# Sixteen tiles of an adapter feed-forward layer: the transpose of the rounded z moved from TensorE to a transposing DMA

## The chip, the core and the metric

One core of one Trainium2 chip runs the whole program. The metric is the device time of one execution in microseconds (us). The engines are TensorE (PE, with its weight loads shown apart as PEld), VectorE (DVE), ScalarE (ACT), GpSimd (POOL) and SyncE (SP), which here only issues DMAs. Each engine runs its own list of instructions in order and waits on semaphores that other engines or DMAs raise.

## The reference

The input x has 16 tiles of 128 rows by 256. Each tile has its own low-rank adapter, and the feed-forward layer has 8-bit activations and weights of -1, 0 and 1:

```
y    = x @ W.T + s[a] * (x @ A[a].T) @ B[a].T          # a = adapter of the tile
gate = quant(y) @ ternary(w_gate).T                    # 1024 columns
up   = quant(y) @ ternary(w_up).T
act  = up * relu(gate)**2
z    = act * rsqrt(mean(act**2) + 1e-6) * subln_weight
out  = x + quant(z) @ ternary(w_down).T                # 256 columns
```

quant(v) rounds each row to integers from -128 to 127, scaled by the row's largest absolute value.

## The kernel before

The tile index is t, from 0 to 15. Everything of two buffers has an index j = t % 2. The kernel is a hand-made software pipeline: each engine has a function `slot(base, n)` that lists its steps for "slot" n, each step belonging to another tile. The order of the instructions on an engine is the order in this list; nothing reorders it. `slots` writes out the first slots, runs a hardware loop (`Fori`, two slots per pass) over the middle ones, and writes out the last ones.

A tile goes through these steps. PE turns x (`turn_x`) and multiplies it by the merged adapter weight (`project`); DVE finds the largest value of the row (`largest_y`), ACT rounds it (`round_y`), PE turns it (`turn_q1`), ACT keeps it (`keep_q1`). PE makes `gate` and `up`; ACT takes the relu, ACT squares the first 384 columns and DVE multiplies them by up, DVE multiplies the other 640 columns of relu by up (`relu_times_up`), and POOL multiplies these by relu again (`times_relu`). POOL multiplies by the norm's weight (`times_norm`), ACT sums squares, DVE finds the largest value (`largest_z`) and the scale.

The part that is changed comes then. ACT writes the rounded z in 32 bits, by adding a constant (`MAGIC_H`) after which the low 16 bits of each word read as a 16-bit float of 1280 plus the integer (`round_z`). PE reads those 16 bits and turns z by eight 128x128 transposes into a bank of 16-bit floats (`turn_q2`, L794). DVE subtracts 1280 on the way out of the bank (`keep_q2`, L543; twice ACT does it). PE multiplies by the down weight in eight matmuls (`down`, L775). DVE scales and adds the residual (`finish`, L558), which raises the semaphore `s_fin`. SP waits for it and stores the tile (`store`, L212).

What stands where matters for the prediction. On PE, slot n holds `down(n-6)` between `gate(n-2)` and `up(n-2)`. On DVE, slot n holds `relu_times_up(n-1)` and right behind it `finish(n-5)`. On SP, slot n is

```
run(load_x, base, n)
run(store, base, n - 7)
if not peeled(base) or 5 <= n < TILES + 3:
    run(load_residual, base, n - 5)
```

Of the kernel before, what the change touches and what calls it, by code (L numbers as in the profile page):

```python
# [23 lines left out]
P = 128  # L24
# [11 lines left out]
def adapter_ffn(nc, x, adapter_of, cond_w, lora_a, lora_b, lora_s, w_gate, w_up, w_down, norm_w, out):  # L36
# [11 lines left out]
    with ExitStack() as ctx:  # L48
# [9 lines left out]
        def pair(name, shape, dt=F32):  # L58
# [25 lines left out]
        up_t = sb("up_t", [P, KD, I], BF16)  # L84
        down_t = sb("down_t", [P, KI, D], BF16)
        g_all = sb("g_all", [P, I])
# [13 lines left out]

        relu, ru, prod, prod_g, z_q = (pair(n, [P, I]) for n in ("relu", "ru", "prod", "prod_g", "z_q"))
        squares = pair("squares", [P, I], BF16)
        q2_t = pair("q2_t", [P, I], BF16)
        o_sb = pair("o_sb", [P, D])
# [7 lines left out]
        up_ps = pb("up_ps", [P, I])  # L112
        z_ps = pb("z_ps", [P, I], F16)
        y_ps = pb("y_ps", [P, HALF])[:, 0:D]
        o_bank = pb("o_ps", [P, HALF])
        o_ps = o_bank[:, 0:D]
        xq_bank = pb("xq_ps", [P, HALF])
# [26 lines left out]
                             "z_max_done", "z_step_done", "z_scale_done", "o_scale_done"))  # L144
        s_zq, s_zturn, s_q2, s_o, s_fin = (sem(n) for n in ("z_rounded", "z_turned", "q2_kept", "o_done", "o_final"))
        s_out = [sem(f"out_stored{n}") for n in range(2)]

        def slots(eng, slot, lag, left=0, ends_itself=False):

            peel = (lag + 3) // 2 * 2
            for n in range(peel):
                slot(0, n)
            with eng.Fori(peel // 2, (TILES - left) // 2) as i:
                for n in range(2):
                    slot(i * 2, n)
            for n in range(TILES - left, TILES + (0 if ends_itself else lag)):
                slot(0, n)  # L160
# [23 lines left out]
        def _(sp):  # L184
# [36 lines left out]
            slots(sp, slot, 7)  # L221
            for n in range(2):
# [3 lines left out]
        def _(pool):  # L226
# [3 lines left out]
                                    pattern=[[-1, P]], channel_multiplier=1).then_inc(s_ident, 1)  # L230
            nc.gpsimd.memset(ones[:], 1.0).then_inc(s_ones, 1)
            nc.gpsimd.memset(half[:], 0.5).then_inc(s_half, 1)

# [59 lines left out]

            slots(pool, slot, 1, left=2)

        @block.scalar
        def _(act):
# [30 lines left out]
            def round_z(base, t, j):  # L328

                act.wait_ge(s_zscale, base + (t + 1))  # L330
                act.wait_ge(s_pg, base + (t + 1))
                if later(base, t - 2):
                    act.wait_ge(s_zturn, base + (t - 1))
                nc.scalar.activation(z_q[j][:], prod_g[j][:], ACT.Identity, bias=MAGIC_H,  # L334
                                     scale=z_scale[j][:]).then_inc(s_zq, 1)

            def keep_q2(base, t, j):

                act.wait_ge(s_zturn, t + 1)
                act.wait_ge(s_q2, t)  # L340
                act.wait_ge(s_o, t - 1)
                nc.scalar.activation(q2_t[j][:], z_ps[:], ACT.Identity, bias=-HALF_BIAS).then_inc(s_q2, 1)

# [40 lines left out]
            def slot(base, n):  # L384
                run(keep_x, base, n)
                run(round_y, base, n - 1)
                run(relu_gate, base, n - 2)
                run(square_of_floor, base, n - 3)
                if not is_last(base, n - 2):
                    run(square_relu, base, n - 2)  # L390
                run(keep_q1, base, n - 1)
                run(sum_squares, base, n - 3)
                if is_last(base, n - 2):
                    run(square_relu, base, n - 2)
                if is_last(base, n - 3):
                    keep_q2(base, n - 5, (n - 5) % 2)
                if not is_last(base, n - 4):
                    run(round_z, base, n - 4)
                else:
                    keep_q2(base, n - 5, (n - 5) % 2)  # L400
                if peeled(base) and n == 0:
                    sum_abs(2)

            slots(act, slot, 4)

        @block.vector
        def _(dve):
# [106 lines left out]
            def round_last_z(base, t, j):  # L514
# [3 lines left out]
                dve.wait_ge(s_zq, t)  # L518
                dve.wait_ge(s_zturn, t - 1)
                nc.vector.tensor_scalar(z_q[j][:], prod_g[j][:], z_scale[j][:], MAGIC_H, ALU.mult, ALU.add).then_inc(s_zq, 1)  # L520

# [15 lines left out]

            def keep_q2(base, t, j):

                dve.wait_ge(s_zturn, base + (t + 1))  # L540
                if later(base, t - 2):
# [3 lines left out]
            def finish(base, t, j, o_ps=o_ps):  # L545

# [9 lines left out]
                if later(base, t - 2) and not is_last(base, t):  # L556
                    dve.wait_ge(s_out[j], 8 * base + 8 * (t - j))
                nc.vector.scalar_tensor_tensor(result[:], o_ps, o_scale[j][:], residual[:], ALU.mult, ALU.add).then_inc(s_fin, 1)  # L558

            def weights(n):  # L560
# [8 lines left out]
                if n == 2:  # L569
                    keep(4, [(down_t[:, h * (KI // 2):(h + 1) * (KI // 2), :].rearrange("p b o -> p (b o)"), ps[:])  # L570
                             for h, ps in enumerate((o_bank, z_ps))])

            def slot(base, n):
                run(largest_y, base, n)
                run(keep_q2, base, n - 5)
                run(step_y, base, n)
# [18 lines left out]

            slots(dve, slot, 5, ends_itself=True)

# [4 lines left out]

            def finish_apart(base, t, j):

                finish(base, t, j, y_ps)


            ending(keep_q2, 4)
            ending(inverse_cube, 0)
# [7 lines left out]
            ending(finish, 4)  # L617
            ending(keep_q2, 3)
            ending(square_of_norm, 1)
# [14 lines left out]
            ending(finish, 2)  # L634
            ending(keep_q2, 0)
            ending(inverse_norm, 0)
            ending(scale_out, 1)
            ending(finish_apart, 1)
            ending(scale_out, 0)
# [3 lines left out]
        def _(pe):  # L643
# [116 lines left out]
            def down(base, t, j):  # L760

                pe.wait_ge(s_q2, base + (t + 1))
                if peeled(base) and t == 0:
                    pe.wait_ge(s_fkept, 6)
                ps = o_ps
                if peeled(base) and t == TILES - 2:

                    ps = y_ps
                    pe.wait_ge(s_yq, TILES)
                elif is_last(base, t):  # L770
# [13 lines left out]

            def turn_q2(base, t, j):

                pe.wait_ge(s_zq, base + (t + 1))
                if peeled(base) and t == 0:
                    pe.wait_ge(s_fkept, 6)
                if later(base, t - 1):  # L790
                    pe.wait_ge(s_q2, base + t)
                as_half = z_q[j][:].bitcast(F16).rearrange("p (i two) -> p i two", two=2)
                for b in range(KI):
                    last = nc.tensor.transpose(z_ps[:, b * P:(b + 1) * P], as_half[:, b * P:(b + 1) * P, 0], ident_h[:])  # L794
                last.then_inc(s_zturn, 1)

            def turn_down():

                pe.wait_ge(s_rnd[2], 1)
                for h, ps in enumerate((o_bank, z_ps)):  # L800
                    for b in range(KI // 2):
# [30 lines left out]
            def slot(base, n):  # L832
# [6 lines left out]
                if peeled(base) and n == 3:  # L839
                    turn_down()  # L840
                if is_last(base, n - 5):
                    run(turn_q2, base, n - 5)
# [4 lines left out]
                if not is_last(base, n - 5):  # L847
                    run(turn_q2, base, n - 5)
                if not peeled(base):
                    return  # L850
                if TILES < n < TILES + 4:
                    stay_fast()

            slots(pe, slot, 6)

# [19 lines left out]
```

## Time and profile before

| | us |
|---|---|
| median of 3 runs (108.46 to 108.58) | 108.55 |
| the profiled execution | 108.38 |
| its span in the trace | 106.6 |
| what lies around the span in the profiled execution | 1.78 |
| PE / DVE / ACT / POOL busy | 92.5 / 88.9 / 83.8 / 83.9 |

The span runs from the first to the last instruction in the trace. The first 34 us prepare the weights and fill the pipeline; from then until about 95 us one tile follows another; the rest empties the pipeline. In the timeline's rows the columns are the start in us, the duration in us, the engine, the line of the kernel, the operation, what it writes and reads, and how many instructions the row merges; SPq is SP's own list, where a DMA row's duration is the time that issuing it took.

### The profile page before, as it was taken

What the parts mean: (1) busy time and instruction counts of PE and PEld (TensorE: products, weight loads), DVE (VectorE), ACT (ScalarE), POOL (GpSimd) and SP (SyncE); (2) the same over time, 40 slices, a digit from 0 to 9 for tenths busy, and PEclk for the clock granted to TensorE, in tenths of its full rate; (3) what the DMA queues carried; (4) which work ended last, traced back from release to release, by engine and by line L of the source; (5) the groups of instructions that cost most, each with busy time, mean ns of one, the idle gap of its engine ahead of it and who ended that gap; (6) DMA issues with size and microseconds to landing.
All of it is one profiled execution on the core that took longest, in us unless ns stands there. A gap on an engine that the chain in (4) does not pass through costs nothing.

```text
span 106.6 us, 2732 instructions
## 1 busy us (share of the span) xinstructions
PE 92.5 (87%) x668; PEld 63.1 (59%) x669; DVE 88.9 (83%) x249; ACT 83.8 (79%) x153; POOL 83.9 (79%) x70
## 2 busy tenths in 40 slices
PE   4988698899977999999899989999999988775890
PEld 4965677756643665666465746556565644564860
DVE  1028379958999999999899999999999999999881
ACT  1324487375999999999999899989998989999600
POOL 3392393897999999999898989898898989968200
PEclk9999999999999999999999999999999999999999
DMA  0999993011141001322323140504131130311112
GB/s 8 181 322 334 394 410 123 6 49 50 48 101 52 0 6 49 102 69 79 106 51 110 37 127 20 148 12 136 48 99 57 42 98 0 98 53 45 55 52 98
DMA packets 11771, 10.34 MB, mean 97 GB/s; under 512 B 3058, under 2 KB 11378, under 8 KB 11762
## 3 DMA queue, kind: packets, MB, share of 16 engines
q1 hardware_dynamic: 11472, 10.10, 30.4%
q10 hardware_dynamic: 290, 0.14, 0.6%
q8 instruction: 4, 0.07, 0.2%
q14 instruction: 5, 0.04, 0.1%
HBM read 8.13 MB, written 2.10 MB: 96 GB/s over the span
## 4 chain that ended last, share of the span: by engine, by line
DVE 37%; issue 21%; PE 18%; ACT 8%; DMA 6%; DVEq 5%; SPq 2%; ACTq 0%
DVE z_max L497 12%; DMA gate_raw<-in_L_ffn_w_gate 6%; DVE y_max L443 4%; PE y_ps L757 4%; ACT relu L364 3%; DVE o_sb L558 3%; PE up_ps L732 3%; DVE q_t L543 2%; DVE o_scale L536 2%; PE o_ps L775 2%; ACT gate_rounded L307 2%; PE gate_ps L689 2%; PE up_ps L689 2%; DVE z_scale L512 2%; PE gate_ps L720 2%
## 5 line engine op out<-in xcount | busy, mean ns | idle before, releaser
L270 POOL TENSOR_TENSOR prod_g<-prod,g_all 128x1024 f32<-128x1024 f32 x16 | 37.9, 2367 | 1.7 <-DVE prod L483 0.6
L278 POOL TENSOR_TENSOR prod<-ru,relu 128x640 f32<-128x640 f32 x15 | 23.1, 1543 | 0.9 <-DVE ru L491 0.5
L775 PE MATMUL o_ps<-down_t,q_t 128*128 128x256 bf16 x120 | 15.7, 274 | 4.7 <-DVE q_t L543 3.3
L497 DVE TENSOR_REDUCE z_max<-prod_g 128x1 f32<-128x1024 f32 x16 | 19.4, 1212 | 0.0
L334 ACT ACTIVATE z_q<-prod_g,z_scale 128x1024 f32<-128x1024 f32 x15 | 17.3, 1152 | 2.2 <-DVE z_scale L512 2.2
L732 PE MATMUL up_ps<-up_t,q_t 128*128 128x512 bf16 x64 | 16.4, 378 | 2.2 <-DVE prod L483 2.2
L775 PEld LDWEIGHTS o_ps<-down_t,q_t 128*128 128x128 bf16 x120 | 10.6, 98 | 11.8 <-DVE q_t L543 6.2
L757 PE MATMUL y_ps<-w_eff,x_t 128*128 x64 | 17.3, 393 | 0.2 <-DVE w_eff L431 0.2
L372 ACT ACTIVATE squares<-prod 128x1024 bf16<-128x1024 f32 x16 | 17.0, 1063 | 0.2 <-DVE prod L483 0.2
L364 ACT ACTIVATE relu<-gate_ps 128x1024 f32<-128x1024 f32 x16 | 16.5, 1029 | 0.1
L720 PE MATMUL gate_ps<-gate_t,q_t 128*128 128x512 bf16 x64 | 16.4, 379 | 0.0
L491 DVE TENSOR_TENSOR ru<-relu,up_ps 128x640 f32<-128x640 f32 x15 | 12.3, 821 | 1.3 <-PE up_ps L732 1.2
L757 PEld LDWEIGHTS y_ps<-w_eff,x_t 128*128 128x128 f32 x64 | 11.0, 190 | 1.5 <-issue 0.5
L286 POOL TENSOR_TENSOR norm<-norm_sq,half 128x1 f32<-128x1 f32 x16 | 8.8, 547 | 3.0 <-DVE norm_sq L473 3.0
L732 PEld LDWEIGHTS up_ps<-up_t,q_t 128*128 128x128 bf16 x64 | 5.2, 96 | 9.3 <-issue 5.4
L794 PE MATMUL z_ps<-ident_h,z_q 128*128 128x128 f16 x128 | 9.8, 219 | 0.4 <-DVE z_q L520 0.4
L794 PEld LDWEIGHTS z_ps<-ident_h,z_q 128*128 128x128 f16 x128 | 8.3, 98 | 2.6 <-DVE z_q L520 0.6
L543 DVE TENSOR_SCALAR q_t<-z_ps 128x1024 bf16<-128x1024 f16 x14 | 9.5, 681 | 0.3 <-PE z_ps L794 0.3
L483 DVE TENSOR_TENSOR prod<-ru,up_ps 128x384 f32<-128x384 f32 (+1 forms) x16 | 9.5, 594 | 0.2
L326 ACT ACTIVATE ru<-relu 128x384 f32<-128x384 f32 (+1 forms) x16 | 9.0, 565 | 0.0
L356 ACT ACTIVATE y_q<-y_ps,y_inv 128x256 f32<-128x256 f32 x16 | 7.8, 486 | 1.5 <-DVE y_inv L457 1.3
L720 PEld LDWEIGHTS gate_ps<-gate_t,q_t 128*128 128x128 bf16 x64 | 6.1, 98 | 4.2 <-ACT q_t L317 0.2
(86 smaller groups left out, 154.2 us busy)
## 6 DMA issues: line engine op xcount, KB each, us to landing
x_in<-in_x SPq DMA_DIRECT2D x16, 128.0 KB, 2.0
out<-o_sb SPq DMA_DIRECT2D x15, 128.0 KB, 1.7
x_res<-in_x SPq DMA_DIRECT2D x14, 128.0 KB, 2.1
gate_raw<-in_L_ffn_w_gate SPq DMA_DIRECT2D x1, 1024.0 KB, 5.9
up_raw<-in_L_ffn_w_up SPq DMA_DIRECT2D x1, 1024.0 KB, 8.1
down_raw<-in_L_ffn_w_down SPq DMA_DIRECT2D x1, 1024.0 KB, 9.0
g_all<-in_L_ffn_subln_weight SPq DMA_DIRECT2D x1, 512.0 KB, 9.8
w_raw<-in_L_cond_W SPq DMA_DIRECT2D x1, 256.0 KB, 4.1
```

The source lines that it names most:

```text
L270: nc.gpsimd.tensor_tensor(prod_g[j][:], prod[j][:], g_all[:], ALU.mult).then_inc(s_pg, 1)
L278: nc.gpsimd.tensor_tensor(prod[j][:, SQ:I], ru[j][:, SQ:I], relu[j][:, SQ:I], ALU.mult).then_inc(s_prodg, 1)
L334: nc.scalar.activation(z_q[j][:], prod_g[j][:], ACT.Identity, bias=MAGIC_H, scale=z_scale[j][:]).then_inc(s_zq, 1)
L364: nc.scalar.activation(relu[j][:], gate_ps[:], ACT.Relu).then_inc(s_relu, 1)
L372: nc.scalar.activation(squares[j][:], prod[j][:], ACT.Square, scale=SHRINK, accum_out=sum_sq[j][:]).then_inc(s_sq, 1)
L491: nc.vector.tensor_tensor(ru[j][:, SQ:I], relu[j][:, SQ:I], up_ps[:, SQ:I], ALU.mult).then_inc(s_ru, 1)
L497: nc.vector.tensor_reduce(z_max[j][:], prod_g[j][:], AX.X, ALU.max, apply_absolute_value=True).then_inc(s_zmax, 1)
L720: last = nc.tensor.matmul(gate_ps[:, HALF * h:HALF * (h + 1)], q1_t[j][:, k, :], gate_t[:, k, HALF * h:HALF * (h + 1)], start=(k == 0), st ...
L732: last = nc.tensor.matmul(up_ps[:, HALF * h:HALF * (h + 1)], q1_t[j][:, k, :], up_t[:, k, HALF * h:HALF * (h + 1)], start=(k == 0), stop=( ...
L757: last = nc.tensor.matmul(y_ps, x_t[j][:, k, :], w, start=(k == 0), stop=(k == KD - 1))
L775: last = nc.tensor.matmul(ps, q2_t[j][:, b * P:(b + 1) * P], down_t[:, b, :], start=(b == 0), stop=(b == KI - 1))
L794: last = nc.tensor.transpose(z_ps[:, b * P:(b + 1) * P], as_half[:, b * P:(b + 1) * P, 0], ident_h[:])
```

## The change

ACT (and DVE for the last tile) now write the rounded z directly as a 16-bit float of 1280 plus the integer. SP issues one transposing DMA per tile, from `z_q` to `q2_t` (`turn_z`), in place of PE's eight transposes and DVE's (or ACT's) subtraction. The 1280 is now inside the multiplied operand, so `down` begins with one more matmul: `less` (a 128x128 tile of -10) by `corr` (the column sums of the down weight, made once by `correction`, copied by DVE). `down` alternates between two PSUM banks, since the bank of the turned z is free. The hardware loops are gone: `slots` writes all slots out. GpSimd sets two more 128x128 constants at the start.

```diff
+            def turn_z(base, t, j):
+                sp.wait_ge(s_zq, t + 1)
+                if t >= 2:
+                    sp.wait_ge(s_o, t - 1)
+                sp.dma_start_transpose(q2_t[j][:], z_q[j][:]).then_inc(s_q2[j], 16)
...
                 run(store, base, n - 7)
                 if not peeled(base) or 5 <= n < TILES + 3:
                     run(load_residual, base, n - 5)
-            slots(sp, slot, 7)
+                run(turn_z, base, n - 6)
+            slots(slot, 7)
...
-            def keep_q2(base, t, j):
-                dve.wait_ge(s_zturn, base + (t + 1))
-                if later(base, t - 2):
-                    dve.wait_ge(s_o, base + (t - 1))
-                nc.vector.tensor_scalar(q2_t[j][:], z_ps[:], HALF_BIAS, None, ALU.subtract).then_inc(s_q2, 1)
...
             def down(base, t, j):
-                pe.wait_ge(s_q2, base + (t + 1))
...
+                if t == 0:
+                    pe.wait_ge(s_corrk, 1)
+                if t >= 2:
                     pe.wait_ge(s_fin, t - 1)
-                elif later(base, t - 1):
-                    pe.wait_ge(s_fin, base + t)
+                nc.tensor.matmul(o_ps[j], less[:], corr[:], start=True, stop=False)
+                pe.wait_ge(s_q2[j], 8 * (t - j) + 16)
                 for b in range(KI):
-                    last = nc.tensor.matmul(ps, q2_t[j][:, b * P:(b + 1) * P], down_t[:, b, :],
-                                            start=(b == 0), stop=(b == KI - 1))
+                    last = nc.tensor.matmul(o_ps[j], q2_t[j][:, b, :], down_t[:, b, :], start=False, stop=(b == KI - 1))
                 last.then_inc(s_o, 1)
...
+            def correction():
+                pe.wait_ge(s_fkept, 6)
+                pe.wait_ge(s_ones, 3)
                 for b in range(KI):
-                    last = nc.tensor.transpose(z_ps[:, b * P:(b + 1) * P], as_half[:, b * P:(b + 1) * P, 0], ident_h[:])
-                last.then_inc(s_zturn, 1)
+                    last = nc.tensor.matmul(corr_ps, ones_h[:], down_t[:, b, :], start=(b == 0), stop=(b == KI - 1))
+                last.then_inc(s_corr, 1)
```

On SP, this is what stood in slots 7 and 8 and the loads ahead of them (x_in is a tile's input, x_res the same rows as residual, o_sb the finished tile; behind "waits" stand the names of the semaphores, o_final being `s_fin`):

```order
L192 DMA x_in1<-in_x 128x256 [waits x_turned]
L212 DMA out_0<-o_sb0 128x256 [waits o_final]
L207 DMA x_res0<-in_x 128x256 [waits o_final]
L192 DMA x_in0<-in_x 128x256 [waits x_turned]
L212 DMA out_0<-o_sb1 128x256 [waits o_final]
L207 DMA x_res1<-in_x 128x256 [waits o_final]
```

And this is what stands there now (z_q is the rounded z, q2_t the turned one):

```order
L193 DMA x_in1<-in_x 128x256 [waits x_turned]
L213 DMA out_0<-o_sb0 128x256 [waits o_final]
L208 DMA x_res0<-in_x 128x256 [waits o_final]
L220 DMA_TRANSPOSE q2_t1<-z_q1 128x8x128 [waits z_rounded]
L193 DMA x_in0<-in_x 128x256 [waits x_turned]
L213 DMA out_0<-o_sb1 128x256 [waits o_final]
L208 DMA x_res1<-in_x 128x256 [waits o_final]
L220 DMA_TRANSPOSE q2_t0<-z_q0 128x8x128 [waits o_done,z_rounded]
```

The transpose of tile t stands behind the store of tile t-1 and the residual's load for tile t+1.

On PE, this stood before in slot 7 around `down` of tile 1, from the transposes that end slot 6 (q1_t and q2_t are the turned y and the turned z):

```order
L794 MATMUL z_ps<-ident_h,z_q1 128x128 [waits q2_kept,z_rounded]
L794 MATMUL z_ps<-ident_h,z_q1 128x128 x7
...
L720 MATMUL gate_ps<-gate_t,q1_t1 128x512 x3
L775 MATMUL o_ps<-down_t,q2_t1 128x256 [waits o_final,q2_kept]
L775 MATMUL o_ps<-down_t,q2_t1 128x256 x7
L732 MATMUL up_ps<-up_t,q1_t1 128x512 [waits prod_done_by_vector,ru_done]
```

And this stands there now (the bank named z_ps is the second bank of down):

```order
L707 MATMUL gate_ps<-gate_t,q1_t1 128x512 x3
L753 MATMUL z_ps<-corr,less 128x256
L756 MATMUL z_ps<-down_t,q2_t1 128x256 [waits q2_turned1]
L756 MATMUL z_ps<-down_t,q2_t1 128x256 x7
L719 MATMUL up_ps<-up_t,q1_t1 128x512 [waits prod_done_by_vector,ru_done]
L719 MATMUL up_ps<-up_t,q1_t1 128x512 x3
L732 MATMUL xq_ps<-ident_h,y_q0 128x128 [waits x_t_kept,q1_kept,y_rounded]
```

The matmuls of down now wait for the DMA (q2_turned1), and `up` of a tile four further on stands behind them as before; the eight transposes at the slot's end are gone.

On DVE, this stood before around `finish` of tile 1 (ru is what `relu_times_up` writes, o_sb what `finish` writes):

```order
L491 TENSOR_TENSOR ru1<-relu1,up_ps 128x640 [waits prod_done_by_gpsimd,up_done,relu_done]
L558 SCALAR_TENSOR_TENSOR o_sb1<-o_ps,o_scale1,x_res1 128x256 [waits x_res_loaded1,o_scale_done,o_done]
L512 RECIPROCAL z_scale1<-z_step1 128x1 [waits z_rounded,z_step_done]
L443 TENSOR_REDUCE y_max1<-y_ps 128x1 [waits y_step_done,y_done]
L543 TENSOR_SCALAR q2_t0<-z_ps 128x1024 [waits o_done,z_turned]
L450 TENSOR_SCALAR y_step1<-y_max1 128x1 [waits y_inv_done,y_max_done]
```

And this stands there now:

```order
L491 TENSOR_TENSOR ru1<-relu1,up_ps 128x640 [waits prod_done_by_gpsimd,up_done,relu_done]
L551 SCALAR_TENSOR_TENSOR o_sb1<-z_ps,o_scale1,x_res1 128x256 [waits x_res_loaded1,o_scale_done,o_done]
L512 RECIPROCAL z_scale1<-z_step1 128x1 [waits z_rounded,z_step_done]
L443 TENSOR_REDUCE y_max1<-y_ps 128x1 [waits y_step_done,y_done]
L450 TENSOR_SCALAR y_step1<-y_max1 128x1 [waits y_inv_done,y_max_done]
```

`finish` still stands behind `relu_times_up`, which waits for `up`; between y_max and y_step the subtraction of 1280 is gone.

## Rows read from the trace of the kernel before

**Rows 1.** The page: span, busy time by engine, share of the last chain by engine.
```profile
span 106.6 us, 2732 instructions
PE 92.5 (87%) x668; PEld 63.1 (59%) x669; DVE 88.9 (83%) x249; ACT 83.8 (79%) x153; POOL 83.9 (79%) x70
...
DVE 37%; issue 21%; PE 18%; ACT 8%; DMA 6%; DVEq 5%; SPq 2%; ACTq 0%
```

**Rows 2.** Windows of two tiles each: length, busy us of each engine, granted clock, DMA.
```profile
55.50:65.30 9.80, 9.28 (x68) 5.84 (x66) 9.46 (x29) 9.28 (x19) 8.92 (x7) 1.00 0.26 80
65.30:75.10 9.80, 9.19 (x67) 5.80 (x65) 9.47 (x29) 9.28 (x19) 8.93 (x7) 1.00 0.27 80
```

**Rows 3.** Groups by line: steps removed, and POOL's three per tile; busy, mean ns | idle.
```profile
L794 PE MATMUL z_ps<-ident_h,z_q 128*128 128x128 f16 x128 | 9.8, 219 | 0.4 <-DVE z_q L520 0.4
L543 DVE TENSOR_SCALAR q_t<-z_ps 128x1024 bf16<-128x1024 f16 x14 | 9.5, 681 | 0.3 <-PE z_ps L794 0.3
L270 POOL TENSOR_TENSOR prod_g<-prod,g_all 128x1024 f32<-128x1024 f32 x16 | 37.9, 2367 | 1.7 <-DVE prod L483 0.6
L278 POOL TENSOR_TENSOR prod<-ru,relu 128x640 f32<-128x640 f32 x15 | 23.1, 1543 | 0.9 <-DVE ru L491 0.5
L286 POOL TENSOR_TENSOR norm<-norm_sq,half 128x1 f32<-128x1 f32 x16 | 8.8, 547 | 3.0 <-DVE norm_sq L473 3.0
```

**Rows 4.** Timeline, 42 to 48 us: one round from down to the next DMAs.
```profile
42.35 1.05 PE L775 MATMUL o_ps<-down_t,q_t 128*128 128x256 bf16 x8
...
43.41 1.02 PE L732 MATMUL up_ps<-up_t,q_t 128*128 128x512 bf16 x4
...
44.91 0.82 DVE L491 TENSOR_TENSOR ru<-relu,up_ps 128x640 f32<-128x640 f32 x1
...
45.65 0.48 DVE L558 SCALAR_TENSOR_TENSOR o_sb<-o_ps,o_scale,x_res 128x256 f32<-128x256 f32 x1
...
46.16 0.34 SPq L212 DMA_DIRECT2D out<-o_sb  x1
...
46.44 0.68 DVE L543 TENSOR_SCALAR q_t<-z_ps 128x1024 bf16<-128x1024 f16 x1
46.54 0.43 SPq L207 DMA_DIRECT2D x_res<-in_x  x1
47.02 0.45 SPq L192 DMA_DIRECT2D x_in<-in_x  x1
...
47.25 0.94 PE L775 MATMUL o_ps<-down_t,q_t 128*128 128x256 bf16 x7 [0.25 <-DVE q_t L543]
```

**Rows 5.** DMA issues by line: count, KB each, median us from issue to landing.
```profile
x_in<-in_x SPq DMA_DIRECT2D x16, 128.0 KB, 2.0
out<-o_sb SPq DMA_DIRECT2D x15, 128.0 KB, 1.7
...
gate_raw<-in_L_ffn_w_gate SPq DMA_DIRECT2D x1, 1024.0 KB, 5.9
...
b_raw<-in_L_cond_Bm SPq DMA_DIRECT2D x2, 64.0 KB, 3.5
```

**Rows 6.** The page's DMA queue: packets, MB, share of 16 engines' span.
```profile
q1 hardware_dynamic: 11472, 10.10, 30.4%
```

**Rows 7.** Timeline, 26 to 31 us: the place where correction is inserted.
```profile
26.67 1.03 PE L732 MATMUL up_ps<-up_t,q_t 128*128 128x512 bf16 x4
...
27.64 1.08 PE L757 MATMUL y_ps<-w_eff,x_t 128*128 x4
27.80 0.82 DVE L491 TENSOR_TENSOR ru<-relu,up_ps 128x640 f32<-128x640 f32 x1
...
28.78 1.03 PE L720 MATMUL gate_ps<-gate_t,q_t 128*128 128x512 bf16 x4
...
30.05 1.02 ACT L364 ACTIVATE relu<-gate_ps 128x1024 f32<-128x1024 f32 x1
```

**Rows 8.** Timeline, 32 to 41 us: the first rounded z, its finish.
```profile
32.86 1.15 ACT L334 ACTIVATE z_q<-prod_g,z_scale 128x1024 f32<-128x1024 f32 x1
...
40.83 0.48 DVE L558 SCALAR_TENSOR_TENSOR o_sb<-o_ps,o_scale,x_res 128x256 f32<-128x256 f32 x1
```

**Rows 9.** Timeline, 102 to 105 us: the last down, finish and store.
```profile
102.88 1.05 PE L775 MATMUL o_ps<-down_t,q_t 128*128 128x256 bf16 x8
...
103.97 0.48 DVE L558 SCALAR_TENSOR_TENSOR o_last<-o_ps,o_scale,x_in 128x256 f32<-128x256 f32 x1
104.48 0.33 SPq L212 DMA_DIRECT2D out<-o_last  x1
```

**Rows 10.** The page's slices of the span: PE busy tenths and granted clock.
```profile
PE   4988698899977999999899989999999988775890
...
PEclk9999999999999999999999999999999999999999
```

More of the change, by code:

```diff
@@ L99, in adapter_ffn @@
         q1_t = pair("q1_t", [P, KD, P], BF16)
-        relu, ru, prod, prod_g, z_q = (pair(n, [P, I]) for n in ("relu", "ru", "prod", "prod_g", "z_q"))
+        relu, ru, prod, prod_g = (pair(n, [P, I]) for n in ("relu", "ru", "prod", "prod_g"))
+        z_q = pair("z_q", [P, I], F16)
+        less = sb("less", [P, P], F16)
+        ones_h = sb("ones_h", [P, P], F16)
+        corr = sb("corr", [P, D], F16)
         squares = pair("squares", [P, I], BF16)
-        q2_t = pair("q2_t", [P, I], BF16)
+        q2_t = pair("q2_t", [P, KI, P], F16)
         o_sb = pair("o_sb", [P, D])
@@ L144, in adapter_ffn, with slots @@
                              "z_max_done", "z_step_done", "z_scale_done", "o_scale_done"))
-        s_zq, s_zturn, s_q2, s_o, s_fin = (sem(n) for n in ("z_rounded", "z_turned", "q2_kept", "o_done", "o_final"))
+        s_zq, s_o, s_fin, s_corr, s_corrk = (
+            sem(n) for n in ("z_rounded", "o_done", "o_final", "corr_done", "corr_kept"))
+        s_q2 = [sem(f"q2_turned{n}") for n in range(2)]
         s_out = [sem(f"out_stored{n}") for n in range(2)]
[L148 to L159, printed above, removed]
+        def slots(slot, lag, ends_itself=False):
+            for n in range(TILES + (0 if ends_itself else lag)):
                 slot(0, n)
@@ L231, in _ @@
             nc.gpsimd.memset(ones[:], 1.0).then_inc(s_ones, 1)
+            nc.gpsimd.memset(ones_h[:], 1.0).then_inc(s_ones, 1)
+            nc.gpsimd.memset(less[:], -HALF_BIAS / P).then_inc(s_ones, 1)
             nc.gpsimd.memset(half[:], 0.5).then_inc(s_half, 1)
@@ L292, in slot @@
                 run(norm_root, base, n - 1)
-            slots(pool, slot, 1, left=2)
+            slots(slot, 1)
         @block.scalar
@@ L331, in round_z @@
                 act.wait_ge(s_pg, base + (t + 1))
-                if later(base, t - 2):
-                    act.wait_ge(s_zturn, base + (t - 1))
-                nc.scalar.activation(z_q[j][:], prod_g[j][:], ACT.Identity, bias=MAGIC_H,
+                if t >= 2:
+                    act.wait_ge(s_q2[j], 8 * (t - j))
+                nc.scalar.activation(z_q[j][:], prod_g[j][:], ACT.Identity, bias=HALF_BIAS,
                                      scale=z_scale[j][:]).then_inc(s_zq, 1)
-            def keep_q2(base, t, j):
[L339 to L342, printed above, removed]
             def keep_x(base, t, j):
@@ L394, in slot @@
                     run(square_relu, base, n - 2)
-                if is_last(base, n - 3):
-                    keep_q2(base, n - 5, (n - 5) % 2)
                 if not is_last(base, n - 4):
                     run(round_z, base, n - 4)
-                else:
-                    keep_q2(base, n - 5, (n - 5) % 2)
                 if peeled(base) and n == 0:
                     sum_abs(2)
-            slots(act, slot, 4)
+            slots(slot, 4)
         @block.vector
@@ L536, in scale_out, with finish @@
                 nc.vector.tensor_scalar(o_scale[j][:], z_step[j][:], norm_inv[j][:], down_c[:], ALU.mult, ALU.mult).then_inc(s_os, 1)
-            def keep_q2(base, t, j):
-                dve.wait_ge(s_zturn, base + (t + 1))
-                if later(base, t - 2):
-                    dve.wait_ge(s_o, base + (t - 1))
-                nc.vector.tensor_scalar(q2_t[j][:], z_ps[:], HALF_BIAS, None, ALU.subtract).then_inc(s_q2, 1)
-            def finish(base, t, j, o_ps=o_ps):
+            def finish(base, t, j):
                 dve.wait_ge(s_o, base + (t + 1))
@@ L557, in finish @@
                     dve.wait_ge(s_out[j], 8 * base + 8 * (t - j))
[L558 removed]
+                nc.vector.scalar_tensor_tensor(result[:], o_ps[j], o_scale[j][:], residual[:], ALU.mult, ALU.add).then_inc(s_fin, 1)
             def weights(n):
@@ L570, in weights @@
                     keep(4, [(down_t[:, h * (KI // 2):(h + 1) * (KI // 2), :].rearrange("p b o -> p (b o)"), ps[:])
-                             for h, ps in enumerate((o_bank, z_ps))])
+                             for h, ps in enumerate((o_bank, z_bank))])
+                if n == 3:
+                    dve.wait_ge(s_corr, 1)
+                    nc.vector.tensor_copy(corr[:], corr_ps).then_inc(s_corrk, 1)
             def slot(base, n):
                 run(largest_y, base, n)
-                run(keep_q2, base, n - 5)
                 run(step_y, base, n)
@@ L594, in slot @@
                 run(inverse_step_z, base, n - 3)
-            slots(dve, slot, 5, ends_itself=True)
+            slots(slot, 5, ends_itself=True)
             def ending(step, back):
@@ L634, in _ @@
             ending(finish, 2)
-            ending(keep_q2, 0)
             ending(inverse_norm, 0)
             ending(scale_out, 1)
-            ending(finish_apart, 1)
+            ending(finish, 1)
             ending(scale_out, 0)
@@ L783, in stay_fast @@
                     nc.tensor.transpose(gate_ps.bitcast(F16)[:, 0:P], ident_h[:], ident_h[:])
[L785 to L792, printed above, removed]
+            def correction():
+                pe.wait_ge(s_fkept, 6)
+                pe.wait_ge(s_ones, 3)
                 for b in range(KI):
-                    last = nc.tensor.transpose(z_ps[:, b * P:(b + 1) * P], as_half[:, b * P:(b + 1) * P, 0], ident_h[:])
-                last.then_inc(s_zturn, 1)
+                    last = nc.tensor.matmul(corr_ps, ones_h[:], down_t[:, b, :], start=(b == 0), stop=(b == KI - 1))
+                last.then_inc(s_corr, 1)
             def turn_down():
                 pe.wait_ge(s_rnd[2], 1)
-                for h, ps in enumerate((o_bank, z_ps)):
+                for h, ps in enumerate((o_bank, z_bank)):
                     for b in range(KI // 2):
@@ L846, in slot @@
                 run(lambda base, t, j: project(base, t, j, adapter), base, n)
[L847 to L850, printed above, removed]
+                if n == 3:
+                    correction()
                 if TILES < n < TILES + 4:
                     stay_fast()
-            slots(pe, slot, 6)
+            slots(slot, 6)
 _INS = ["x", "itok_B_0_6", "L0_cond_W", "L0_cond_A", "L0_cond_Bm", "L0_cond_scalings", "L0_ffn_w_gate", "L0_ffn_w_up",
```

25 lines of the change are left out of this document (7 added, 18 removed).

## The prediction

> **What bounds the kernel now.** I read the page first: all four engines are busy for 79 to 87% of the span, and DVE has the largest share of the chain that ended last [rows 1]. The windows say more than these averages: while tiles follow one another, two tiles take 9.8 us, 4.9 us each, and DVE is busy for 9.46 us of the 9.8, above PE, ACT and POOL; TensorE's granted clock is 1.00 [rows 2]. So DVE's own list sets the pace in that stretch, with PE, ACT and POOL close behind. The timeline shows the second thing to know: what comes after `finish` of a tile on other engines, above all on SP [rows 4].
>
> **What is removed.** DVE loses L543, 0.68 us per tile, and PE eight transposes, about 0.61 us of pipelined time per tile [rows 3]. If nothing else changed, POOL would be the next bound with 2.37 + 1.54 + 0.55 = 4.46 us per tile [rows 3], so no more than some 0.44 us per tile is to be had. The loops written out, the second bank for down and 16-bit stores of ACT, whose 128x1024 pass costs the same columns, touch no term of that size; I take them at nothing, covered by the waits that follow below.
>
> **What is added, and the loop that it closes.** The order on SP decides. The transpose of tile t stands behind the store of tile t-1, and the store waits for `finish` of t-1. `finish` of t-1 needs `down` of t-1, and that now waits for the transpose of t-1. So the transposes can't run ahead, however early z is rounded: each one starts only when the tile before is finished. One turn of this loop, from the end of one `finish` to the end of the next, has these parts:
>
> 1. SP: `finish` ends at 45.65 + 0.48 = 46.13; the store, the residual's load and then a third DMA are issued, the third starting at 47.02 [rows 4]. The transpose takes the place of that third one: 0.89 us.
> 2. T, the transpose from issue to landing: not in the trace; see below.
> 3. PE woken: the wait for L543 (46.44 + 0.68 = 47.12) let L775 start at 47.25 [rows 4]: 0.13 us.
> 4. `down`: from its start at 42.35 to the start of `up` at 43.41 [rows 4]: 1.06 us. The added matmul by `corr` stands ahead of the wait and is hidden by it.
> 5. `up` of a tile four further on: 1.02 us [rows 4]. It is on the path because DVE's list has `relu_times_up` of that tile ahead of `finish`.
> 6. DVE woken by `up`: 27.80 - (26.67 + 1.03) = 0.10 us [rows 7].
> 7. `relu_times_up` and `finish`: 44.91 to 45.65 + 0.48 [rows 4]: 1.22 us.
>
> The turn is 0.89 + 0.13 + 1.06 + 1.02 + 0.10 + 1.22 = 4.42 us plus T. The pace is the longer of 4.9 and 4.42 + T. No transfer in the trace lands in under 1.7 us [rows 5], so the loop is the longer one whatever T is within the rows. The other work (DVE's largest values, POOL, ACT, PE's gate, q1 and y) fits beside SP and T in each turn, as no engine has as much as 6 us of work per tile [rows 2].
>
> **T.** The transposing DMA moves 256 KB from SBUF to SBUF. Bounds: between x_in (128 KB, 2.0 us) and gate_raw (1024 KB, 5.9 us) [rows 5] each further 128 KB costs 3.9 / 7 = 0.56 us, so a plain copy of 256 KB would land in 2.6 us: the lower end. The upper end is gate_raw's own 5.9 us, four times the bytes. In between count pieces. If a transpose moves rows of 128 values (256 bytes), there are 1024 of them. The queue's 11472 packets took 30.4% of 16 engines' 106.6 us [rows 1, 6], 45 ns each, so 1024 on 16 engines take 2.9 us; added to what x_in's 2.0 us holds beyond its own 128 pieces (0.36 us), that is 4.5 us. The row with the same number of pieces, b_raw (128 x 8 pieces of 64 bytes each time), landed in 3.5 us [rows 5]. I take the middle of these two, T = 4.0 us.
>
> The Trainium skill (Advanced Engine Details and Errata, X-Bar Transpose) says that on this chip transposing DMAs are as fast as regular ones, 350 to 400 GB/s. No row here shows one; by that, T would be an estimated 2.4 us (x_in's 2.0 with its 0.35 us of bytes at 375 GB/s replaced by 0.70), and the sum below 136.
>
> **The start.** `correction` puts eight 128x256 matmuls (1.06 us as in part 4) behind `project` in PE's slot 3, which ended at 28.72. That moves gate of the next tile, which ended at 29.81; ACT took it up at 30.05 [rows 7], 0.24 us later, so 0.8 us reach the first rounded z (DVE's copy of the column sums, of `finish`'s size, falls into the same delay). That z ended at 32.86 + 1.15 = 34.01 [rows 8]; with 0.1 us for SP to wake, the first transpose starts at 34.9 and the first `finish` ends 0.13 + 1.06 + 1.02 + 0.10 + 1.22 = 3.53 us after it lands: 38.4 + T. Before it was 41.3 [rows 8]; at T = 4.0 it is 42.4.
>
> **The middle.** `finish` of tiles 1 to 10 follow with full turns: 10 x (4.42 + T).
>
> **The end.** For tiles 11 to 15 no `up` stands between `down` and `finish`. From `down` to `finish` it is 102.88 to 103.97, plus 0.48 [rows 9]: with waking 0.13 + 1.09 + 0.48 = 1.70. Two of the five still have store and load ahead (0.89), three have the store only (46.54 - 46.13 = 0.41 [rows 4]): 5 x 1.70 + 2 x 0.89 + 3 x 0.41 + 5T = 11.5 + 5T. From the end of the last `finish` (104.45) the span lasts 2.15 us [rows 1, 9], as before.
>
> **Sum.** Span 38.4 + T + 44.2 + 10T + 11.5 + 5T + 2.15 = 96.25 + 16T. Around the profiled span lie 1.78 us, and the median of the runs is 0.17 us above that execution: 98.2 + 16T. With T = 4.0, 162.2; I predict 162 us. T counts sixteen times, so it carries the uncertainty: 139.8 at 2.6, 192.6 at 5.9.
>
> **The rivals.**
>
> *The transpose is as quick as a plain copy.* T of 2.4 to 3.0 gives 137 to 146 us. For it: bytes alone would allow it. Against it: b_raw's many small pieces took 3.5 us with a quarter of the bytes [rows 5].
>
> *TensorE's clock falls.* A turn of 8.4 us holds under 5 us of PE work, and PE stands still for over 3 us in one piece in each. In the trace the granted clock is full in all 40 slices, but PE is busy in nearly all of them too, no slice but the very last under four tenths [rows 10], so it shows nothing of such gaps. At the lower of the two levels `down` and `up` would take up to twice as long: 10 x 2.08 + 5 x 1.06 = 26 us more, 188 us; if it falls in part of the turns only, some 170 to 180. The Trainium skill (TensorE: Matmul & The Clock Gate, Part 1) says that the engine is throttled by default and activity releases it; by that, long waits for a DMA speak for this rival.
>
> *The transpose is slower than its pieces.* If pieces are smaller or go out one after another, T is over 5, and the time over 178 us; at 5.9, 192.6.
>
> *Faster than before.* This needs 4.42 + T under 4.9, that is T under 0.48 us, and then POOL's 4.46 us per tile would be the pace: ten turns x 0.44 less, about 104 us. The point from which it decides is T = 0.48; the quickest row is 1.7 [rows 5]. That the loop is not closed, so that transposes overlap, would be the other way to it, but SP's list shows the store ahead of each transpose.
>
> **Chances.** The forecast, T from 3.0 to 5.0 at full clock, 146 to 178 us: 0.52. Plain copy's speed: 0.15. Clock fallen in part or wholly: 0.18. T above 5: 0.13. Faster: 0.01, and no change 0.01. The range reaches from 138 (T = 2.5) to 200 (T = 4.8 at the lower clock, or 6.3 at the full one), which leaves out the ends of the rivals, less than 2 in 10. About 0.2% is what a measurement of this kernel can tell from no change; slower by more than that has 0.98, as every case but the last two ends there.
>
> **What would show it.** The transposes start about 0.9 us after each `finish`, never two in flight. PE's largest wait is at the down matmuls, released by the DMA into q2_t; SP's is the store's wait for `finish`. The turn is 8.4 us in the middle and some 6.5 at the end; busy shares of DVE, ACT and POOL fall to about half or two thirds. The first `finish` ends near 42. I am wrong in T if the turn differs while the 4.42 us besides it hold, wrong in the loop if a transpose starts ahead of the `finish` before it, and wrong in the clock if down's eight matmuls take about 2 us.

## The result, and the profile after

| | before | after |
|---|---|---|
| median of the runs, us | 108.56 | 165.08 (164.02 to 165.72) |
| ratio to before, 95% interval | | 1.5155 (1.5083 to 1.5226) |
| the profiled execution, us | 108.38 | 165.72 |
| its span, us | 106.6 | 164.0 |

The time lies 3 us above the forecast of 162. Medians here and below take in all executions, while the ratios leave out those that were over 1.5% slower than the fastest of their kernel. The page of the changed kernel begins like this (span, busy time, granted clock by slice, the DMA queue, the last chain by engine and its first groups by line):

```profile
span 164.0 us, 2310 instructions
PE 107.5 (66%) x564; PEld 69.3 (42%) x564; DVE 83.7 (51%) x236; ACT 81.8 (50%) x151; POOL 83.7 (51%) x72
...
PEclk9999999999955879598769969955999586785555
...
q1 hardware_dynamic: 28368, 14.29, 34.8%
...
DMA 34%; PE 34%; ACT 13%; issue 6%; SPq 5%; DVE 5%; ACTq 0%; DVEq 0%
```

Against [rows 1] the other engines do about the work they did, in half as much again of time. DVE had 37% of the chain and has 5%; the DMA and PE have a third each. The clock was full in every slice [rows 10] and now falls from the twelfth slice on (each slice is 4.1 us), where PE first stands still for a transpose. PE's busy time grew from 92.5 to 107.5 us with 104 fewer matmuls counted: it works at the lower clock for part of the time.

Who waited for whom, longest first (us in total, times, longest; the two rows above these are ACT's and POOL's waits of 42 and 41 us in the same turns):

```profile
...
DVE ru L491 <- PE up_ps L719: 41.3, 11, 5.9
PEld z_ps L756 <- DMA q_t<-z_q: 27.1, 8, 4.3
PEld o_ps L756 <- DMA q_t<-z_q: 25.7, 7, 4.9
PE z_ps L756 <- DMA q_t<-z_q: 23.9, 8, 3.9
PE o_ps L756 <- DMA q_t<-z_q: 23.1, 7, 4.5
```

PE waits for the DMA ahead of `down`, 47 us in total (PEld's rows are the same waits), and DVE waits for `up` behind it, 41 us. This is one full turn of the loop in the timeline at full clock:

```profile
96.21 0.48 DVE L551 SCALAR_TENSOR_TENSOR o_sb<-o_ps,o_scale,x_res 128x256 f32<-128x256 f32 x1
...
96.72 0.34 SPq L213 DMA_DIRECT2D out<-o_sb  x1
...
97.11 0.43 SPq L208 DMA_DIRECT2D x_res<-in_x  x1
...
97.64 1.23 SPq L220 DMA_TRANSPOSE q_t<-z_q  x1
...
100.93 1.05 PE L756 MATMUL z_ps<-down_t,q_t 128*128 128x256 f16 x8 [2.52 <-DMA q_t<-z_q]
101.82 1.03 PE L719 MATMUL up_ps<-up_t,q_t 128*128 128x512 bf16 x4
...
102.94 0.82 DVE L491 TENSOR_TENSOR ru<-relu,up_ps 128x640 f32<-128x640 f32 x1 [2.38 <-PE up_ps L719]
...
103.68 0.48 DVE L551 SCALAR_TENSOR_TENSOR o_sb<-z_ps,o_scale,x_res 128x256 f32<-128x256 f32 x1
```

`finish` ends at 96.69, the store, the residual's load and the transpose go out one behind the other, `down` starts 3.29 us after the transpose's issue, then `up`, `relu_times_up` and `finish` at 104.16: 7.47 us. The next turn, from the same timeline, is one of the slowest:

```profile
104.18 0.34 SPq L213 DMA_DIRECT2D out<-o_sb  x1
...
104.57 1.63 SPq L208 DMA_DIRECT2D x_res<-in_x  x1
...
106.29 1.23 SPq L220 DMA_TRANSPOSE q_t<-z_q  x1
...
109.59 1.89 PE L756 MATMUL o_ps<-down_t,q_t 128*128 128x256 f16 x8 [4.53 <-DMA q_t<-z_q]
...
111.28 1.91 PE L719 MATMUL up_ps<-up_t,q_t 128*128 128x512 bf16 x4
...
114.02 0.48 DVE L551 SCALAR_TENSOR_TENSOR o_sb<-o_ps,o_scale,x_res 128x256 f32<-128x256 f32 x1
```

It takes 10.34 us. Issuing the residual's load lasts 1.63 us instead of 0.43, so the transpose goes out later, PE stands still for 4.53 us instead of 2.52, and `down` and `up` take 1.89 and 1.91 us instead of 1.05 and 1.03: the clock has fallen. The same two rows of [rows 4] were 1.05 and 1.02.

DMA issues by line (count, KB where the view has them, median us from issue to landing), to be read against [rows 5]; the last one is the transpose, which lands 3.2 us after its issue starts:

```profile
out<-o_sb SPq DMA_DIRECT2D x15, 128.0 KB, 1.7
x_res<-in_x SPq DMA_DIRECT2D x14, 128.0 KB, 2.3
...
q_t<-z_q SPq DMA_TRANSPOSE x16, 3.2
```

### The profile page after: what moved, and what is told of

The parts are those of the page before. It is cut to its first block, busy times and chain, and to the rows that moved or that the text cites. A ratio compares the mean times of both kernels' runs of the same rounds, so it can differ in the third digit from the quotient of the medians.

```text
span 164.0 us, 2310 instructions
## 1 busy us (share of the span) xinstructions
PE 107.5 (66%) x564; PEld 69.3 (42%) x564; DVE 83.7 (51%) x236; ACT 81.8 (50%) x151; POOL 83.7 (51%) x72
## 3 DMA queue, kind: packets, MB, share of 16 engines
q1 hardware_dynamic: 28368, 14.29, 34.8%
## 4 chain that ended last, share of the span: by engine, by line
DMA 34%; PE 34%; ACT 13%; issue 6%; SPq 5%; DVE 5%; ACTq 0%; DVEq 0%
DMA q_t<-z_q 31%; PE up_ps L719 10%; PE z_ps L756 7%; PE o_ps L756 6%; ACT squares L376 5%; DMA gate_raw<-in_L_ffn_w_gate 4%; ACT z_q L345 3%; PE y_ps L744 3%; SPq L208 2%; DVE o_sb L551 2%; PE gate_ps L707 2%; PE xq_ps L732 1%; SPq L213 1%; ACT gate_rounded L318 1%; ACT relu L368 1%
## 5 line engine op out<-in xcount | busy, mean ns | idle before, releaser
L756 PE MATMUL z_ps<-down_t,q_t 128*128 128x256 f16 x64 | 12.0, 350 | 23.9 <-DMA q_t<-z_q 23.9
L328 ACT ACTIVATE q_t<-xq_ps 128x256 bf16<-128x256 f16 x16 | 6.2, 384 | 41.8 <-PE xq_ps L732 41.8
L756 PE MATMUL o_ps<-down_t,q_t 128*128 128x256 f16 x64 | 11.6, 343 | 23.1 <-DMA q_t<-z_q 23.1
L719 PE MATMUL up_ps<-up_t,q_t 128*128 128x512 bf16 x64 | 23.6, 508 | 0.5 <-DVE prod L483 0.5
L744 PE MATMUL y_ps<-w_eff,x_t 128*128 x64 | 21.1, 460 | 0.3 <-DVE w_eff L431 0.2
L756 PEld LDWEIGHTS z_ps<-down_t,q_t 128*128 128x128 f16 x64 | 6.9, 118 | 28.8 <-DMA q_t<-z_q 27.1
L756 PEld LDWEIGHTS o_ps<-down_t,q_t 128*128 128x128 f16 x64 | 7.0, 118 | 27.5 <-DMA q_t<-z_q 25.7
L345 ACT ACTIVATE z_q<-prod_g,z_scale 128x1024 f16<-128x1024 f32 x15 | 17.1, 1142 | 1.6 <-DMA q_t<-z_q 1.6
L744 PEld LDWEIGHTS y_ps<-w_eff,x_t 128*128 128x128 f32 x64 | 13.6, 235 | 2.3 <-issue 0.7
L719 PEld LDWEIGHTS up_ps<-up_t,q_t 128*128 128x128 bf16 x64 | 7.5, 121 | 8.3 <-issue 5.2
```

What stands on the lines that cost most here:

```text
L719: last = nc.tensor.matmul(up_ps[:, HALF * h:HALF * (h + 1)], q1_t[j][:, k, :], up_t[:, k, HALF * h:HALF * (h + 1)], start=(k == 0), stop=( ...
L744: last = nc.tensor.matmul(y_ps, x_t[j][:, k, :], w, start=(k == 0), stop=(k == KD - 1))
L756: last = nc.tensor.matmul(o_ps[j], q2_t[j][:, b, :], down_t[:, b, :], start=False, stop=(b == KI - 1))
```

## The experiments

All times are compared with the kernel before, run on the same chip as the experiment. The first theory is that of the prediction: SP's order closes a loop from `finish` of one tile over the transpose to `finish` of the next, and the turn of this loop is the pace. Its rivals: the transposing DMA itself is too slow for the pipeline, wherever it stands; the lower clock is the cause; or writing out the loops costs something.

### The transpose ahead of the store

```diff
+                run(turn_z, base, n - 6)
                 run(store, base, n - 7)
...
-                run(turn_z, base, n - 6)
```

> In SP's slot the transpose stands ahead of the store of the tile before it, all else as in the changed kernel. Theory (the store ahead of the transpose closes a loop through finish): a transpose then waits only for the finish two tiles back, a round of 1.4 (SP) + 3.2 (transpose) + 3.5 (down to finish) = 8.1 us holds two tiles, under the 4.9 us per tile of before; about 108 us, between 104 and 115, with the granted clock back at 1.00 in the middle. Rival (the transposing DMA itself, or PE at the lower clock, sets the pace): 140 us or more.

Measured: 108.47 us, 0.9967 of before (0.9931 to 1.0003). The whole loss is gone by moving one line. It puts the transpose ahead of the residual's load too, and in slot n that load waits for the same `finish`, of tile n-7, as the store does (`load_residual` waits for `s_fin` to reach n-6, as `store` does). Either of the two ahead of the transpose would close the loop; no run moves one of them alone. Windows as in [rows 2]:

```profile
55.50:65.30 9.80, 9.14 (x54) 5.66 (x56) 9.43 (x31) 9.80 (x20) 9.80 (x8) 1.00 0.63 148
65.30:75.10 9.80, 9.06 (x56) 5.88 (x56) 9.45 (x31) 9.80 (x21) 9.62 (x8) 1.00 0.62 149
```

POOL and ACT are busy nearly without a gap, and the clock is full. The stores of SP show the pace, two of them with the transpose between them from the timeline:

```profile
64.88 0.35 SPq L213 DMA_DIRECT2D out<-o_sb  x1
...
66.55 1.23 SPq L220 DMA_TRANSPOSE q_t<-z_q  x1
...
69.35 0.35 SPq L213 DMA_DIRECT2D out<-o_sb  x1
```

That is 4.47 us per tile, near the 4.46 us that POOL's three instructions take [rows 3] and below the 4.9 of before. So the removed work on DVE does bring what it could, 0.4 us per tile. The two ends give it back: the first `finish` ends at 42.09 instead of 41.31, the ten middle turns take 45.28 us instead of 49.14, and from there to the last `finish` it is 16.53 us instead of 14.00. The rival that the transposing DMA or the clock is the limit in itself is out.

### up ahead of down

```diff
-                run(down, base, n - 6)
                 run(up, base, n - 2)
+                run(down, base, n - 6)
```

> The changed kernel with up ahead of down in PE's slot. Theory (up and then relu_times_up stand between down and finish in each turn): both leave the loop, 1.0 to 1.9 us of up and 0.84 of relu_times_up per turn, ten turns: 136 to 147 us. Rival (up is hidden, the transpose alone makes the turn): 163 to 168 us.

Measured: 137.75 us, 1.2613 of before (1.2518 to 1.2708). With `up` and `relu_times_up` off the loop its turns take 5.8 to 6.1 us for the most part instead of 7.5 to 10.3. Two `finish` in a row from the timeline, 5.75 us apart:

```profile
91.19 0.48 DVE L551 SCALAR_TENSOR_TENSOR o_sb<-o_ps,o_scale,x_res 128x256 f32<-128x256 f32 x1 [0.87 <-PE o_ps L756]
...
95.86 1.05 PE L756 MATMUL z_ps<-down_t,q_t 128*128 128x256 f16 x8 [0.80 <-DMA q_t<-z_q]
...
96.94 0.48 DVE L551 SCALAR_TENSOR_TENSOR o_sb<-z_ps,o_scale,x_res 128x256 f32<-128x256 f32 x1 [0.69 <-PE z_ps L756]
```

That `up` of another tile stood between `down` and `finish` was thus part of the price, as the prediction's parts 5 to 7 had it.

### Keeping PE at work

PE first waits for the `finish` of the tile before, and then multiplies into that tile's bank, whose values have been read, while the transpose is on its way. The result of these matmuls is not used.

```diff
                 nc.tensor.matmul(o_ps[j], less[:], corr[:], start=True, stop=False)
+                if t >= 1:
+                    pe.wait_ge(s_fin, t)
+                for n in range(32):
+                    nc.tensor.matmul(o_ps[1 - j][:, 0:P], ident_h[:], ones_h[:], start=True, stop=True)
                 pe.wait_ge(s_q2[j], 8 * (t - j) + 16)
```

> The changed kernel with 32 extra 128x128 matmuls (into the bank of the other tile's down, whose values are already read) ahead of each wait for a transpose. Theory (the lower granted clock lengthens down and up, which are on the loop): down and up take 1.06 and 1.02 us in all turns and the time falls by about 15 us to about 150. Rival (the clock costs nothing, as PE's extra time is hidden by the transpose): 163 to 168 us.

Measured: 160.79 us, 1.474 of before (1.4656 to 1.4824): a gain, but 4 us instead of 15. The turns say why. Five of the ten middle turns took 7.41 to 7.46 us, with `down` to `finish` at 3.22 us, so the clock does lengthen the loop. Four others had an issue of the residual's load of 1.25 to 1.80 us, and in two of these the clock fell after it. In the tenth the transpose itself took 2.13 us to issue instead of 1.23, and the clock fell as well. The packets of the queue that loads instructions rose to 9 from 5, and one of them fell into each of the five windows with a long issue. The next run has the same PE time in fewer instructions.

```diff
-                for n in range(32):
-                    nc.tensor.matmul(o_ps[1 - j][:, 0:P], ident_h[:], ones_h[:], start=True, stop=True)
+                for n in range(9):
+                    nc.tensor.matmul((z_bank, o_bank)[j][:], ident_h[:], down_t[:, 0:2, :].rearrange("p b o -> p (b o)"),
+                                     start=True, stop=True)
```

> As the run with 32 extra matmuls, but with 9 matmuls of 512 columns in their place: the same PE time in a quarter of the instructions. Theory (that run kept its gain in the turns without a load of instructions, 7.4 us each, and lost it to four loads of instructions that delayed SP's DMAs by 1 to 1.4 us and let the clock fall again): with fewer loads more turns at 7.4 to 7.5 us, 150 to 155 us. Rival (the long issues on SP come from something else, every second turn): 159 to 163 us again.

Measured: 154.04 us, 1.417 of before (1.409 to 1.425). Nine of the ten middle turns took 7.4 to 7.9 us, and only one had a long issue (1.95 us). The clock is full in nearly all of the 40 slices:

```profile
PEclk9999999999999999999999999999999999997899
```

From the timeline, one of these turns, where `down` takes 1.05 us and the nine filling matmuls (L757) end ahead of the transpose:

```profile
99.48 2.10 PE L757 MATMUL z_ps<-down_t,ident_h 128*128 128x512 f16 x9
...
99.68 1.23 SPq L220 DMA_TRANSPOSE q_t<-z_q  x1
...
103.07 1.05 PE L761 MATMUL o_ps<-down_t,q_t 128*128 128x256 f16 x8 [1.48 <-DMA q_t<-z_q]
```

The changed kernel thus paid an estimated 10 us for the lower clock: 165 against 154, of which about 1 us is one long issue less. What goes with the long issues shows in the DMA queues. Around the 1.72 us issue of the changed kernel at 70.18,

```profile
q1 hardware_dynamic: 140, 0.13, 19.2%
q8 instruction: 1, 0.02, 3.9%
```

a packet of the instruction queue q8 is there. So it is in all eight windows around the long issues of these turns (two of the changed kernel, five of the first filling run, one of the second), and in none of four windows around ordinary ones (0.43 us). In the run with `up` first, the four such packets after the start (near 41, 64, 89 and 114 us) fell where SP was issuing nothing, and no plain issue on the loop was long. That the load holds up SP's issue is the reading that fits; it is not shown, as no run changed the loads of instructions alone.

### Two half transposes

```diff
-                sp.dma_start_transpose(q2_t[j][:], z_q[j][:]).then_inc(s_q2[j], 16)
+                for h in range(2):
+                    sp.dma_start_transpose(q2_t[j][:, h * (KI // 2):(h + 1) * (KI // 2), :],
+                                           z_q[j][:, h * HALF:(h + 1) * HALF]).then_inc(s_q2[j], 16)
```

(and the waits on `s_q2` count twice as far)

> The changed kernel with each transpose issued as two of 512 columns. If SP's 1.23 us of issuing go with the number of pieces, each half is issued in about 0.65 us, the second lands about when the whole one did, T stays at 3.2 to 3.4 us and the time at 163 to 168. If issuing is a fixed cost of the operation, each half takes 1.2 us, T becomes 4.4 us and the time some 180 us.

Measured: 170.93 us in one run, between the two times expected. The line's own view (issue time min/median/max in ns, then landing):

```profile
L221 SPq DMA_TRANSPOSE q_t<-z_q x32: 1194/1262/1572, 34.6 to 162.1; - x32
...
DMA to landing us min/median/max: 2.4/2.5/3.5
```

Half the columns take as long to issue (1.26 against 1.23 us), but land 0.7 us sooner after it (2.5 against 3.2). From the first issue to `down` it is now 3.8 us in most turns against 3.3. By these two sizes T is an estimated fixed part of 1.8 us, with 1.2 us of issuing in it, and 0.7 us per 512 columns. The second expectation had the fixed issue right and the landing of the second half 0.6 us too late.

### Only the loops

The kernel before with `slots` of the changed one, so with all loops written out:

```diff
-            peel = (lag + 3) // 2 * 2
-            for n in range(peel):
-                slot(0, n)
-            with eng.Fori(peel // 2, (TILES - left) // 2) as i:
-                for n in range(2):
-                    slot(i * 2, n)
-            for n in range(TILES - left, TILES + (0 if ends_itself else lag)):
+            for n in range(TILES + (0 if ends_itself else lag)):
                 slot(0, n)
```

> The kernel before with its hardware loops written out and nothing else changed. Theory (the loops' bookkeeping is hidden): within 0.5 us of before. Rival (the loops cost time on DVE, as the idle pieces called issue in the chain stand there): 1 to 3 us less.

Measured: 108.49 us, 0.9967 of before (0.9931 to 1.0002): the loops are worth nothing that this measurement tells, as the theory had it.

### Versions that beat both

The order of the first experiment gains 0.4 us per tile and loses it at both ends. At the end the last tile's z has nobody's work to hide behind; its transpose starts at 99.24, after a store that waits for `finish`, and `down` starts at 102.34. The next version turns this one tile on PE again, and ACT and DVE copy one half each out of the bank:

```diff
+                if not is_last(base, n - 6):
+                    run(turn_z, base, n - 6)
...
+            def turn_last_z():
+                t = TILES - 1
+                pe.wait_ge(s_zq, t + 1)
+                for h in range(2):
+                    bank = gate_ps[:, HALF * h:HALF * (h + 1)].bitcast(F16)
+                    for b in range(KI // 2):
+                        at = (h * (KI // 2) + b) * P
+                        last = nc.tensor.transpose(bank[:, b * P:(b + 1) * P], z_q[t % 2][:, at:at + P], ident_h[:])
+                    last.then_inc(s_zturn, 1)
```

> The order with the transpose ahead of the store, and the last tile's z turned by PE into the bank of gate and copied by ACT and DVE in halves, with no DMA. Theory (at the end the transpose of the last tile is in nobody's shadow, 3.1 us plus 0.9 us of waiting for the store on SP): the last finish comes about 2.5 us earlier, 105.5 to 106.5 us. Rival (the end is set by something else): 108 us again.

Measured: 106.33 us, 0.978 of before (0.9739 to 0.9822). The last `finish` starts at 101.46 in its timeline, against 103.42 in the first experiment. Then the column sums, which delay the first z, were moved from PE's slot 3 to slot 5:

> As the run with the last tile on PE, with the column sums made in slot 5 instead of slot 3. Theory (the eight matmuls delay the first rounded z by 0.8 us): the first store starts 0.3 to 0.8 us earlier and the time falls by as much. Rival (PE's slot 5 is as full, or POOL sets the pace by then): no difference.

```diff
-                if n == 3:
+                if n == 5:
                     correction()
...
-                if n == 3:
+                if n == 5:
                     dve.wait_ge(s_corr, 1)
```

Measured: 108.86 us, and by the ratio 0.993 of before (0.9886 to 0.9973), worse than the version it came from. The timeline around the first `down`:

```profile
34.11 1.33 SPq L220 DMA_TRANSPOSE q_t<-z_q  x1
...
36.10 1.04 PE L792 MATMUL z_ps<-down_t,ones_h 128*128 128x256 f16 x8
...
39.95 0.42 DVE L572 CAST corr<-z_ps 128x256 f16<-128x256 f32 x1
...
40.42 0.39 PE L761 MATMUL o_ps<-corr,less 128*128 128x256 f16 x1 [2.21 <-DVE corr L572]
40.61 1.91 PE L767 MATMUL o_ps<-down_t,q_t 128*128 128x256 f16 x8
```

The first transpose did start 0.8 us earlier (34.11 against 34.92), but DVE's copy of the sums stood behind its largest value and scale of another tile, 2.8 us after the sums were made; PE waited 2.21 us, and the clock fell. The next version makes the sums in slot 4, and the version with slot 3 runs once more beside it:

> As the run with the last tile on PE, with the column sums made in slot 4. Theory (in slot 5 DVE's copy of the sums stood behind its largest value and scale, so the first down waited 2.2 us for it and the clock fell; in slot 4 the copy is done well ahead of the first down): the first transpose starts at 34.1 to 34.9 and down of tile 0 does not wait for the copy, 0 to 0.8 us below the run with the sums in slot 3, which runs beside it. Rival (the copy is late in slot 4 as well): 1 to 3 us above it.

> The run with the last tile on PE and the sums in slot 3 once more, on the same chip as the run with the sums in slot 4: 106 to 106.7 us, 0.975 to 0.985 of the kernel before.

Measured on one chip: 105.53 us with the sums in slot 4, 0.9703 of before (0.9667 to 0.9739), and 106.42 us with them in slot 3, 0.9764 (0.9722 to 0.9805). In slot 4 the copy is in time, and `down` of the first tile waits for the transpose alone:

```profile
35.38 0.41 DVE L572 CAST corr<-z_ps 128x256 f16<-128x256 f32 x1
...
37.52 0.27 PE L761 MATMUL o_ps<-corr,less 128*128 128x256 f16 x1
37.57 0.81 PEld L767 LDWEIGHTS o_ps<-down_t,q_t 128*128 128x128 f16 x8 [0.17 <-DMA q_t<-z_q]
```

This is the best version found, 3% below the kernel before. The gain of slot 4 over slot 3 is 0.7 us by the ratios (0.9 by the medians). That is near what the prediction had taken for the delay (0.8), but the two intervals overlap, so the gain is not shown beyond doubt.

## Why the prediction came out, point by point

The mechanism holds: the first experiment takes away the loop, and the loss with it. That the size came so close is luck: T was sized too long, `down` to `finish` too short, and the two errors nearly cancel (-0.72 and +0.77 us per turn). What is left is mostly SP's 0.30 us per turn, 3 us in ten turns. Means of the ten middle turns, each read from the timeline as above:

| part of the turn | predicted | measured |
|---|---|---|
| end of `finish` to the transpose's issue | 0.89 | 1.19 |
| issue to `down` (T and waking) | 4.13 | 3.41 |
| `down` to the end of `finish` | 3.40 | 4.17 |
| turn | 8.42 | 8.77 |

*SP.* In eight of the ten turns 0.89 to 0.96 us, as predicted; in two 2.1 and 2.2, with the long issue of the residual's load. That was not foreseen. The prediction named the store as what ties a transpose to the `finish` before it; the residual's load ahead of it waits for the same `finish`.

*T.* The step that sized T between 3.5 and 4.5 us missed: it landed in 3.2 us (3.0 to 4.2). The count of pieces was near, as the queue had 28368 - 11472 = 16896 more packets, 1056 per transpose. Their price was not. The queue's time rose from 30.4% of 16 x 106.6 us [rows 6] to 34.8% of 16 x 164.0, by 395 us, which is 23 ns per packet where I had taken 45, the mean of the whole queue before. Its packets were of 880 bytes in the mean (10.10 MB in 11472), those of the transposes of about 250 (4.19 MB more in 16896). With 23 ns the same working gives, after the fact, 1.64 + 1.54 = 3.2 us. b_raw, the other bound, was the better neighbour with 3.5 us; taking the middle of the two led away from it. The Trainium skill's rule that transposing DMAs are as fast as regular ones (Advanced Engine Details and Errata, X-Bar Transpose) is not borne out here for a single one: 3.2 us, where the estimate by it was 2.4. Of these 3.2 us, 1.2 are issuing, against 0.34 to 0.43 for a plain DMA.

*down to finish.* The forecast's full clock failed. The 3.40 us hold in the two turns at full clock (3.22 and 3.23), but the clock fell in at least a part of the eight others, to 4.9 us at worst: 1.89 us for `down` and 1.91 for `up`. By the prediction's own sign, `down` at about 2 us, it was wrong in the clock. What happened was the second rival, which I gave 0.18, and not the forecast's own case, which had 0.52. With T = 4.0 it would have ended at 170 to 180; with the real T the forecast without it would have ended near 98.2 + 16 x 3.2 = 149. Keeping PE at work brought 154. The Trainium skill (TensorE: Matmul & The Clock Gate, Part 1) has the engine throttled by default and released by activity; the rows agree, since the added matmuls took the mean granted clock of the execution from 0.83 to 0.99.

*Start.* The first transpose started at 34.98 (predicted 34.9), the first `finish` ended at 42.25 (42.4).

*End.* The five last turns took 31.8 us (31.5), again with less T and more for `down`, 1.9 us instead of 1.05 in three of them. From the last `finish` to the end of the span 2.2 us (2.15).

*What was costed at nothing.* Writing out the loops cost nothing that the run of the kernel before could tell. In the changed kernel two long issues, each with a load of instructions in its window, cost 1.3 and 1.2 us on the loop; whether the written-out loops brought these loads there, no run shows.

## What to carry to other kernels

When a step is moved to a DMA queue, read what stands ahead of it in that queue's list and what those entries wait for: a store or a load that waits for the end of a tile, ahead of the new DMA, ties each tile to the end of the one before it, and moving one line was worth 57 us here. Then look for the last tile, which has no other tile to hide a 3 us transfer behind, and leave it on the engine that is free by then. A wait of PE can cost twice, once itself and once for the clock at which the work behind it runs, which was an estimated 10 us here.

## What the runs showed of the hardware that was not expected

- A transposing DMA of 128x1024 16-bit values from SBUF to SBUF took 1.23 us to issue on SP and landed 3.2 us after the issue began; one of 512 columns took 1.26 us to issue and landed in 2.5 us. It made 1056 packets, an estimated 23 ns of a DMA engine's time each.
- An issue of a plain DMA that otherwise took 0.43 us took 1.25 to 1.95 us in seven turns, and in all seven a load of instructions (queue q8) fell into the same window; that it is the cause is not shown. More instructions meant more loads: 5 packets in the changed kernel, 6 with nine extra matmuls per tile, 9 with 32.
- After 13 of the 15 waits of PE for a transpose in the changed kernel (2.1 to 4.5 us) the granted clock was at the lower level for at least a part of the next matmuls, and after two (2.52 and 2.96 us) it was full, so the length of the wait alone does not order them. Nine matmuls of 512 columns in each wait held it at full speed in nearly all slices.
